# Holding the loads of the results until 45 visits are done, and giving DVE all subtractions of the seventh iteration

**Trace summary.** The page is one execution under the profiler, slowest core; times in us unless marked ns, Lnnn a source line. Parts: engine busy times, 40 slices in busy tenths (PEclk is TensorE's granted clock), DMA queues, the critical chain, the costliest instruction groups (busy, mean ns, idle before and its releaser), DMA issues.

```text
span 359.1 us, 7100 instructions
## 1 busy us (share of the span) xinstructions
PE 321.9 (90%) x2269; PEld 213.1 (59%) x2269; DVE 256.3 (71%) x567; ACT 215.6 (60%) x380; POOL 195.4 (54%) x215
## 2 busy tenths in 40 slices
PE   8799889899999999998898699989899999999772
PEld 4455445555656655655455355745588888888432
DVE  1498899999998998988898775882334444444486
ACT  4439598888797888886786874241155555555110
POOL 4436648566665483666354686776036565656500
PEclk9999899999999999999898899998999999999897
DMA  7735522730745327219332222266345554457833
GB/s 205 258 120 158 169 95 94 237 147 4 234 149 187 95 105 235 118 44 312 118 115 85 75 88 95 79 239 229 87 127 166 165 169 144 126 148 231 317 118 117
DMA packets 37316, 53.89 MB, mean 150 GB/s; under 512 B 7450, under 2 KB 30109, under 8 KB 35232
## 3 DMA queue, kind: packets, MB, share of 16 engines
q1 hardware_dynamic: 33488, 44.77, 37.9%
q0 software_dynamic: 3792, 8.66, 7.3%
HBM read 40.16 MB, written 15.21 MB: 154 GB/s over the span
## 4 chain that ended last, share of the span: by engine, by line
PE 37%; POOL 18%; DVE 18%; issue 15%; ACT 8%; DMA 3%; SPq 0%; POOLq 0%; DVEq 0%; ACTq 0%
PE ps L1282 20%; POOL y_dram L618 10%; PE ps L1315 5%; PE ps L1412 4%; POOL z L938 4%; DVE neg_max L1012 3%; PE ps L1439 3%; POOL k_head L921 3%; ACT z L1180 2%; DVE z L1001 2%; ACT z L1171 2%; DVE o_norm L1030 2%; DMA y_dram<-xn,ids 2%; DVE z L1084 1%; PE ps L1427 1%
## 5 line engine op out<-in xcount | busy, mean ns | idle before, releaser
L938 POOL TENSOR_TENSOR z<-z,all_max 128x1024 f32<-128x1024 f32 x22 | 54.7, 2489 | 53.0 <-ACT z L1171 52.9
L1012 DVE TENSOR_REDUCE neg_max<-ps 128x4 f32<-128x1024 f32 x64 | 77.2, 1212 | 7.4 <-PE ps L1427 4.8
L1171 ACT ACTIVATE z<-ps 128x1024 f32<-128x1024 f32 x60 | 61.2, 1020 | 22.4 <-PE ps L1412 20.9
L618 POOL DMA_INDIRECT y_dram<-xn,ids x47 | 46.5, 990 | 45.1 <-issue 27.4
L1412 PE MATMUL ps<-q_t,k_head 32*128 32x256 f32 x448 | 65.2, 410 | 5.8 <-ACT z L1171 3.7
L1180 ACT ACTIVATE z<-z 128x1024 f32<-128x1024 f32 x60 | 63.2, 1054 | 10.5 <-POOL z L938 5.2
L1439 PE MATMUL ps<-k_head,q_t 32*128 32x512 f32 x224 | 65.0, 657 | 0.0
L1412 PEld LDWEIGHTS ps<-q_t,k_head 32*128 32x128 f32 x448 | 39.4, 189 | 28.0 <-ACT z L1171 16.7
L1001 DVE TENSOR_TENSOR z<-z,all_max 128x1024 f32<-128x1024 f32 x38 | 48.9, 1286 | 0.4 <-issue 0.3
L748 PE MATMUL ps<-w_gu,xn_t 128*128 x188 | 48.4, 380 | 0.0
L632 DVE TENSOR_TENSOR k_t<-ps,k_t 128x128 f32<-128x128 f32 x47 | 13.7, 292 | 43.8 <-ACT k_t L701 43.8
(11 more groups left out here) (153 smaller groups left out, 535.3 us busy)
## 6 DMA issues: line engine op xcount, KB each, us to landing
all_max<-max_dram SPq DMA_DIRECT2D x16, 1024.0 KB, 4.8
ctx_t<-sorted_rows SPq DMA_DIRECT2D x47, 136.0 KB, 2.4
sorted_rows<-clear_tile SPq DMA_DIRECT2D x17, 136.0 KB
x<-in_x SPq DMA_DIRECT2D x8, 256.0 KB, 5.2
ctx_t<-in_ctx_t SPq DMA_DIRECT2D x8, 256.0 KB, 5.1
w_gu<-in_gate SPq DMA_DIRECT2D x4, 512.0 KB, 6.2
w_gu<-in_up SPq DMA_DIRECT2D x4, 512.0 KB, 7.5
w_d<-in_down SPq DMA_DIRECT2D x1, 2048.0 KB, 10.5
```

Of the source, the lines that this page charges most:

```text
L618: nc.gpsimd.indirect_dma_start(y_dram, bass.IndirectOffsetOnAxis(ap=ids[:, v:v + 1], axis=0), y_rows[v % RING], None, bounds_check=PAIRS - ...
L938: nc.gpsimd.tensor_tensor(z_tile(b, u, kt), z_tile(b, u, kt), all_max[:, u // 2, u % 2, :], ALU.add).then_inc(less_max_done[1], 1)
L1012: nc.vector.tensor_reduce(neg_max[:, g, 8 * hp:8 * hp + 8].rearrange("p (j t) -> p j t", t=ST)[:, :, t], src.rearrange("p r (m k) -> p (r ...
L1171: nc.scalar.activation(z_tile(b, u, kt), ps_slot[SLOT_AT["t", b, i] % SCORE_SLOTS].rearrange("p r n -> p (r n)"), ACT.Abs).then_inc(abs_do ...
```

**Starting point.**

- median of 3 runs: 362.7 us
- profiled execution: 360.94 us, span 359.1 us
- busy over the span: PE 321.9, DVE 256.3, ACT 215.6, POOL 195.4 us
- mean granted clock of TensorE: 0.966
- chain that ended last: PE 37%, POOL 18%, DVE 18%, issue 15%, ACT 8%, DMA 3%
- 325 to 339 us: DMA share 0.90, 312 GB/s
- loads of results, issue to landing: 4.1 / 5.5 / 6.9 us (min / median / max)
- waits of DVE's result copies for scatters: 1.8 us, in 2 copies, longest 1.2 us

**Task.**

```python
scores = jnp.abs(jnp.einsum('bhsd,bhtd->bhst', Qf, Kf)) / np.sqrt(HEAD_DIM)   # Qf, Kf: fft of Q, K
w = jax.nn.softmax(scores, axis=-1)
x = x + (w @ V, heads joined) @ Wo.T + bo
flat = layernorm(x)
topk_scores, topk_idx = jax.lax.top_k(flat @ router_w.T + router_bias, 2)
combine = softmax(topk_scores) placed at topk_idx
hidden = silu(gate_all) * up_all            # of the chosen experts, 256 -> 128
out = einsum('nk,nkd->nd', combine, down_all) + (silu(flat @ sh_gate.T) * (flat @ sh_up.T)) @ sh_down.T
x = x + out
```

**Patch.** The loads of the results (L567) now wait first for 45 finished visits, beside each batch's own condition. In the iteration of batch 6, the seventh of eight, DVE subtracts the maximum in all eight slots and POOL in none. So that this can be, DVE has a subtraction in its list in slots 1, 3 and 5 too, ahead of what else it does there, and the counts for which ACT waits are worked out from each batch's own split. In all other iterations the split stays.

```diff
+LOADS_FROM = VISITS - 2
-DVE_ORDER = [("sub",), ("reads", "heads"), ("sub",), ("reads", "search"), ("sub", "reads"), ("reads",), ("sub", "reads"), ("o2", "sub", "f_router")]
+DVE_ORDER = [("sub",), ("sub", "reads", "heads"), ("sub",), ("sub", "reads", "search"), ("sub", "reads"), ("sub", "reads"), ("sub", "reads"),
+             ("o2", "sub", "f_router")]
 LESS_MAX_POOL = (1, 3, 5)
+SEVENTH_LESS_MAX_POOL = ()
...
 def pool_takes(b):
+    if b == B - 2:
+        return SEVENTH_LESS_MAX_POOL
     return LAST_LESS_MAX_POOL if b == B - 1 else LESS_MAX_POOL
...
+    done = sum((at in pool_takes(n)) == bool(where) for n in range(b) for at in range(PAIR_SLOTS))
+    return done + sum((at in pool_takes(b)) == bool(where) for at in range(i + 1))
...
+            sp.wait_ge(y_done, LOADS_FROM)
             for b in range(B):
                 far = sp.value_load(visit_word[0:1, 2 * WORDS + b:2 * WORDS + b + 1], min_val=RING + 1, max_val=VISITS + RING)
                 sp.wait_ge(y_done, far)
...
-                    if b >= 0 and i in LESS_MAX_POOL:
+                    if b >= 0 and i in pool_takes(b):
                         less_max(b, i)
...
-                        if what == "sub" and b >= 0 and i not in LESS_MAX_POOL:
+                        if what == "sub" and b >= 0 and i not in pool_takes(b):
                             less_max(b, i)
```

More of the change, by code:

```diff
@@ L126, in pool_takes @@
 def pool_takes(b):
+    if b == B - 2:
+        return SEVENTH_LESS_MAX_POOL
     return LAST_LESS_MAX_POOL if b == B - 1 else LESS_MAX_POOL
 def less_max_number(b, i, where):
-    return sum((at in pool_takes(b)) == bool(where) for at in range(i + 1)) + b * (
-        len(LESS_MAX_POOL) if where else PAIR_SLOTS - len(LESS_MAX_POOL))
+    done = sum((at in pool_takes(n)) == bool(where) for n in range(b) for at in range(PAIR_SLOTS))
+    return done + sum((at in pool_takes(b)) == bool(where) for at in range(i + 1))
 def head_of(u, j):
```

**After the run.** Run time went up by 0.73%.

The changed kernel took 362.22 us (median of 20 runs, 360.62 to 365.45), the kernel before 362.1 us in 20 runs beside them (358.66 to 367.8). The ratio is 1.0073, interval 1.0047 to 1.01: slower by a little, and within 2%. The two medians are nearer to each other than that, in part because runs over 1.5% above the fastest of their kernel are left out of the ratio, and these are five of before and none of after.

What follows compares the result with a forecast made beforehand. DVE, the fullest vector engine, was to bound the seventh iteration, and copies waiting for scatters the end. +1.7 us there and -1.5 us at the end gave +0.2 on 362.7 us, rounded to 362.8 us, range 359.3 to 365.3.

Steps and rivals of the forecast that it cites:

- second half: End of the kernel: holding the loads gains about 1.7 us, less some 0.2 us delay of the first load.
- The seventh iteration: Batch 6: DVE gets 3.6 us more work, 0.7 and 1.2 us come back, about 1.7 us lost.
- The last visits: Before the last result copy: DVE's 1.8 us of waits for scatters go, last visit ends 1.8 us earlier.
- The end: Behind the visits: no gain at the first combination, shared units 1.8 us earlier, DVE's 1.59 us wait gone.
- the first combination: At the end: starts at 338.4 to 339.8 us against 339.17, a load needing 4.1 to 5.5 us; no gain.
- the shared expert's first product: At the end: PE's last shared units start 1.8 us earlier, so DVE's 1.59 us wait at 343.61 disappears.
- keep up: At the end: loads after the first need only match DVE's 1.6 us per batch.
- a way to be faster: Last units: PE, unhalted by scatters, holds its higher clock and DVE's work fits free time; about 359 us, chance 0.02.

**Why the prediction was right in the total and wrong in its second half.**

The prediction was 362.8 us (359.3 to 365.3), no change to speak of, made of a loss of 1.7 us in the seventh iteration and a gain of 1.5 us at the end. (Its own sum, 362.7 and 0.2, gives 362.9.) Measured were 362.22 us and a ratio of 1.0073 (1.0047 to 1.01). That the total came out is luck: the gain was a loss, and something not forecast gave time back.

**The main cause.** Both parts of the change cost time: 1.35 us in the iteration, and 3.40 us at the end less 1.66 us won in the last visits, 1.74 us, in the traces of the two kernels. Each part alone gave a ratio above 1: 1.0066 (1.001 to 1.0122) with the loads held and nothing else changed, 1.0064 (1.0021 to 1.0107) with the iteration changed and the loads early. Of the 3.1 us, 1.17 came back on the way (below), and with 0.18 us that one trace was behind already the two spans are 2.1 us apart, 361.2 and 359.1.

Runs at a like clock say the same for the iteration. Those whose mean granted clock was 0.98 or more had a median span of 354.7 us before (15 runs), 356.6 us with only the seventh iteration changed (10 runs), and 358.65 us with the whole change (16 runs): about 2 us at each step. For the loads this yardstick is weak, as the change moves the clock itself. With only the loads held none of the 12 runs reached 0.98, and in the 11 of them at 0.972 or less the median span was 360.1 us, against 361.15 us in 32 such runs of before. What holding the loads costs therefore rests on the end of the traces and on the ratio.

**The seventh iteration: right, size near.** The prediction took three subtractions of 1.2 us from POOL to DVE, took off 0.7 us for a head normalisation that POOL had slowed, and let 1.2 us fill free time. Measured by windows, the iteration went from 23.55 to 24.90 us. DVE's busy time in it rose by 2.35 us (21.90 to 24.25) and its free time fell by 1.00 us (1.65 to 0.65); the difference is the 1.35 us. (The 2.8 us of free time that the prediction read belong to a stretch of 26 us that began 8 us ahead of the iteration.) The normalisation took 0.69 us where it had taken 1.40. The Trainium skill, "SBUF — State Buffer", section "Who interferes with whom", says that DVE and GpSimd share one pair of SBUF ports as an exclusive lock; the trace agrees, with these 0.7 us.

The size is known to some tenths only. The unchanged iteration took 23.55 us in one profile and 23.14 us in another, where DVE had 0.65 us free and the normalisation took 2.17 us. The changed iteration took 24.90 us in three profiles, at a mean clock of 1.00, 0.93 and 0.93, and 25.24 and 25.78 us in two others at 0.93. In each of the five DVE was busy for 24.25 to 24.67 us. That DVE's work limits it is read from this; with the three subtractions moved behind DVE's other work it took 25.97 us, so the other place is no cure.

**The last visits: right.** A visit is 128 rows through one expert, and ends with a result copy on DVE. The waits of 1.8 us for scatters went when the loads were held, and the stretch from the fifth last result copy to the last fell from 7.49 to 5.83 us. With the loads started early again, and the iteration changed, a wait of 1.43 us was back at the last copy.

**The end: wrong, and this is the step that failed.** The prediction had the first combination start as early as before, DVE's wait of 1.59 us for the shared expert's first product disappear, and later loads keep up, so that the kernel would end 1.5 us earlier. The first two came: the first combination started at 339.37 against 339.17 us, though DVE was free 1.3 us earlier and waited 1.42 us for its load, and the 1.59 us went. What failed is the rest. The stretch from the last result copy to the end of the span grew from 20.27 to 23.67 us. In the other profiles it was 23.9 us with the loads held and nothing else changed, 22.3 us in a second profile of the whole change, and 20.3 us with the iteration changed and the loads early. One profile with early loads, the slowest run of the kernel with the late subtractions, had 23.0 us, so loads held are not the only way to a long end. The parts of the 3.40 us, by DVE's waits:

- Late loads, +2.34 us: the 1.42 us, and 0.92 us for the second batch, which "keep up" had left out. All eight loads began at 335.79 us and later, where the first had begun at 326.11, and moved together, with the DMA engines 0.99 busy from 338 to 346 us.
- The wait for the shared expert's first product, -1.59 us.
- The down products, +2.48 us, which the sum had not at all. PE ended its gate and up products at 344.36 us in place of 346.93, DVE read the last of them at 347.72 in place of 348.17, and so PE sat idle for 4.19 us in place of 2.07. Its clock fell to 0.50, the 16 down products took 6.72 us in place of 3.69, and DVE waited 3.05 us for them in place of 0.57.
- The remaining 0.17 us have no one cause.

What the forecast had in its sum came to a gain of 1.83 us (1.66 and 1.59, less 1.42). The 0.92, 2.48 and 0.17 us that it had not made of this the loss of 1.74 us.

With PE kept busy by 26 other matmuls in that gap the clock stayed 1.00, and the products took 3.62 us; the idle time and not the late loads is thus what lengthened them. It is not shown that this shortens the kernel. The added matmuls held the products up by 1.45 us, DVE still waited 1.95 us, and the end took 22.3 us, no less than in the second profile of the whole change, where the products took 5.19 us.

The Trainium skill, "TensorE: Matmul & The Clock Gate", section "What's actually happening", has the array's clock halved by default and released by activity. In these profiles it fell in all three that held the loads and left the gap open (3.86 to 4.56 us), and stayed up where the gap was filled. With the loads early and a gap of 2.07 us it fell in one profile of three. The prediction had seen the clock as a way to be faster only: that PE, no longer halted by scatters, would hold it. PE did hold it longer for the gate and up products (7.03 us in place of 8.35), which only made the gap behind them longer.

**What gave time back.** Changing the seventh iteration went with higher mean clocks: 10 of 12 runs at 0.98 or more, and 9 of 12 with the late subtraction, against 15 of 58 before. With the loads held as well it was 16 of 32, and with only the loads held none of 12. The median over all runs of the kernel with only the iteration changed was 359.37 us, 2.8 us below before. In the profile pair 1.17 us came back between 193.49 us and the visits. The windows of the two kernels there, before first:

```profile
180.00:210.00 30.00, 24.03 (x215) 15.66 (x219) 25.36 (x56) 23.76 (x28) 16.47 (x16) 0.89 0.27 95
```

```profile
180.00:210.00 30.00, 22.31 (x220) 14.74 (x219) 28.21 (x59) 23.46 (x28) 12.10 (x12) 0.94 0.26 90
```

The clock was 0.89 before and 0.94 after. The first 0.82 us of it came back by the next head normalisation: from DVE's first subtraction of the last iteration to there it took 10.51 us before and 9.69 us after. But it took 9.69 us as well with only the loads held, so this part does not need the change of the iteration. That the higher clocks come from POOL's relief was only argued, and no run isolated it: why time came back stays open. The ratios cannot settle such sums either. The loads alone gave 1.0066, the iteration alone 1.0064 and both together 1.0073, each with an interval of a quarter to half a per cent to either side, where the parts are half a per cent in size.

**What to carry to other kernels.**

When transfers are held back to free the DMA engines for other work, set their landing against the moment when the consumer will be free after the change, not against its old start: here the copies won 1.3 us and the consumer gave all of it back waiting. Then follow each engine that ends its part sooner to its next wait: PE was quicker by 1.3 us at its gate and up products, sat idle 2.1 us longer, and its next products took 3 us longer at half the clock. Where runs spread by 3%, look at the granted clock of each run before believing a median or a ratio, and remember that the change can move the clock itself. Profile an unchanged stretch more than once: here it varied by 0.4 us, and the changed one by 0.9.

**What the runs showed of the hardware.**

- A gap of 4.19 us on PE was followed by 16 products at 6.72 us in place of 3.69, one of 4.56 us by 6.57, and one of 3.86 us by 5.19; filled without a gap they took 3.62. A gap of 2.19 us was followed by 5.38 us; gaps of 2.07 us by 3.69 us in two profiles and by 5.38 in a third. So the shorter gap is not safe.
- The runs of the kernel before differ in mean granted clock from 0.96 to 0.985 and in span from 354.0 to 366.1 us. With the work of one iteration moved from POOL to DVE the median of all runs fell by 2.8 us, while at a clock of 0.98 or more it rose by 1.9.
- A fall of the clock in a stretch that DVE limits can cost nothing: 24.90 us at 1.00 and, in two other profiles, at 0.93. It is not always so: with the same work and the same mean clock of 0.93 the iteration took 25.24 us in one profile, and 25.78 us in another, whose clock was down later in it, from 182 to 186 us.
- The same DVE operation, 128x512 with both inputs in SBUF, took 0.69 us alone and 1.40 and 2.17 us when it began beside a subtraction on POOL.
